# Direct comparison of the first two chunks of edges with target rows broadcast by DMA, in a graph network with layer norm

## The diff under test

Chunks 0 and 1 are no longer spread by TensorE. Each one's row of 1,000 integer targets is broadcast by DMA to all 128 partitions, into `y_wide`, the memory of `y_rows`, which gets three partitions more; VectorE compares it with the integer columns `targets`. The loads of `targets_by_chunk` go to ScalarE's DMA queue. On SyncE's queue come row 0, the target columns, the edges of chunk 0, row 1, and the edges of chunks 1 to 3. The spreads begin with chunk 2, and TensorE issues them behind the sums of chunk 0. ScalarE sets the firsts of chunks 0 and 1 before it rounds the parts; VectorE matches chunk 0 before it makes its side of the parts, and chunk 1 right after.

```diff
--- before.py
+++ after.py
@@ -72,6 +72,7 @@
 RANGES_CHUNK, REACH_CHUNK, NEED_CHUNK = 5, 16, 19
 TOP_EXP = 127 + 62
 WARM_UP = 8
+DIRECT = 2
 NORM_OPS = 16
 HOISTED = 2
 AWAKE = 4
@@ -185,7 +186,8 @@
         h1_hi, h1_lo = sb("h1_hi", [128, 2, HALVES, GROUP], F32R), sb("h1_lo", [128, 2, HALVES, GROUP], F32R)
         h2_hi, h2_lo = sb("h2_hi", [128, 2, HALVES, GROUP], F32R), sb("h2_lo", [128, 2, HALVES, GROUP], F32R)
         yT = sb("yT", [128, 2, GROUP])
-        y_rows = sb("y_rows", [NODES_P, RING, NODES_J, NODE_DIM])
+        y_wide = sb("y_wide", [128, RING, NODES_J, NODE_DIM])
+        y_rows = y_wide[0:NODES_P, :, :, :]
         stats = sb("stats", [NODES_P, RING, NODES_J, 6])
         n_stat = NORM_BATCH * NODES_J
         st = sb("st", [NODES_P, 8, n_stat])
@@ -216,6 +218,9 @@
         targets_hi = within(h2_lo_flat, CHUNK * EDGE_TILE, 128, (CHUNK * EDGE_TILE,))
 
         halves = [slice(n * HALF * EDGE_TILE, (n + 1) * HALF * EDGE_TILE) for n in range(2)]
+        row_len = CHUNK * EDGE_TILE
+        row_wide = [within(y_wide[:].rearrange("p g j c -> p (g j c)"), c * row_len, 128, (row_len,)).bitcast(I32)
+                    for c in range(DIRECT)]
         min_row, max_row = within(x_flat, 0, 1, (tiles,)), within(x_flat, tiles, 1, (tiles,))
         below, above = (within(x_flat, (2 + k * (IN_FLIGHT - 1)) * tiles, 1, (IN_FLIGHT - 1, tiles))
                         for k in range(2))
@@ -257,6 +262,7 @@
         bottom_rounded, top_rounded = sem("bottom_rounded"), sem("top_rounded")
         parts_ready, selected, spread, matched = sem("parts_ready"), sem("selected"), sem("spread"), sem("matched")
         firsts_set, cols_ready = sem("firsts_set"), sem("cols_ready")
+        row_landed = [sem(f"row_landed{c}") for c in range(DIRECT)]
         summed, sums_stored = sem("summed"), sem("sums_stored")
         spare_chosen, rows_ready, copied_out = sem("spare_chosen"), sem("rows_ready"), sem("copied_out")
         scattered = [sem(f"scattered{u}") for u in range(CHUNK)]
@@ -307,8 +313,11 @@
 
         @block.sync
         def _(sp):
-            for at in (0, LO_ROWS):
-                sp.dma_start(targets_by_chunk[at:at + chunks, :, :], target_rows).then_inc(by_chunk_landed, 16)
+            def load_row(c):
+                sp.dma_start(row_wide[c], target_rows[c:c + 1, :, :].rearrange("c u e -> c (u e)")
+                             .to_broadcast([128, CHUNK * EDGE_TILE])).then_inc(row_landed[c], 16)
+
+            load_row(0)
             sp.dma_start(targets[:], target_cols).then_inc(targets_landed, 16)
 
             def load_edges(c, k):
@@ -324,7 +333,10 @@
                              zeros[:, 0:zero_cols].rearrange("p (o z) -> p o z", o=1)
                              .to_broadcast([128, 2, zero_cols])).then_inc(table_zeroed, 16)
 
-            for c in range(4):
+            load_edges(0, 0)
+            for c in range(1, DIRECT):
+                load_row(c)
+            for c in range(1, 4):
                 load_edges(c, c)
             sp.wait_ge(w1e_cleared, 1)
             for dst, src in ((w1x_raw[:], W1[0:NODE_DIM, :]),
@@ -563,7 +575,7 @@
             def spread_half(c, b, n):
 
                 if n == 0:
-                    pe.wait_ge(selected, c + 1)
+                    pe.wait_ge(selected, c - DIRECT + 1)
                 half = slice(n * HALF * EDGE_TILE, (n + 1) * HALF * EDGE_TILE)
                 nc.tensor.matmul(t_row_ps[2 * b + n][0:EDGE_TILE, 0:HALF * EDGE_TILE], select[:, b, :],
                                  target_parts[:, half], start=True, stop=True).then_inc(spread, 1)
@@ -593,14 +605,15 @@
                                             start=True, stop=True)
                 last.then_inc(summed, 1)
 
-            for c in range(2):
+            for c in range(DIRECT):
+                sum_chunk(c, c % 2)
                 for n in range(2):
                     if c == 0:
                         pe.wait_ge(parts_ready, n + 1)
                     if c == 0 and n == 1:
                         pe.wait_ge(top_rounded, 1)
-                    spread_half(c, c, n)
-            for c in range(2 + PART_CHUNKS):
+                    spread_half(c + 2, c % 2, n)
+            for c in range(DIRECT, 2 + PART_CHUNKS):
                 spread_next(c, c % 2)
                 sum_chunk(c, c % 2)
                 if c == RANGES_CHUNK:
@@ -753,8 +766,8 @@
 
             def select_chunk(c, b):
 
-                if not isinstance(c, int) or c > 1:
-                    act.wait_ge(spread, 2 * c - 2)
+                if not isinstance(c, int) or c >= DIRECT + 2:
+                    act.wait_ge(spread, 2 * (c - DIRECT) - 2)
                 nc.scalar.activation(select[:, b, :], pick[:, bass.ds(c, 1)].to_broadcast([128, EDGE_TILE]),
                                      ACT.Copy).then_inc(selected, 1)
 
@@ -765,13 +778,18 @@
                     sums_ps[b][0:EDGE_TILE, 0:CHUNK * EDGE_COLS], ACT.Copy).then_inc(sums_stored, 1)
 
 
+            for at in (0, LO_ROWS):
+                act.dma_start(targets_by_chunk[at:at + chunks, :, :], target_rows).then_inc(by_chunk_landed, 16)
             act.wait_ge(ident_made, 2)
             nc.scalar.activation(silu_probe[:], ident[:, 0:1], ACT.Silu).then_inc(silu_loaded, 1)
 
             act.wait_ge(pick_made, 3)
-            select_chunk(0, 0)
-            select_chunk(1, 1)
+            select_chunk(2, 0)
+            select_chunk(3, 1)
             raw = targets_by_chunk.rearrange("p u e -> p (u e)")
+            act.wait_ge(firsts_made, 2)
+            set_firsts(0, 0)
+            set_firsts(1, 1)
             act.wait_ge(by_chunk_landed, 32)
             act.wait_ge(parts_cleared, 1)
             for n in range(2):
@@ -779,13 +797,10 @@
                                      raw[LO_ROWS:LO_ROWS + chunks, halves[n]], ACT.Copy).then_inc(bottom_rounded, 1)
             nc.scalar.activation(target_parts[0:chunks, halves[1]], raw[0:chunks, halves[1]], ACT.Copy)\
                 .then_inc(top_rounded, 1)
-            act.wait_ge(firsts_made, 2)
-            set_firsts(0, 0)
-            set_firsts(1, 1)
-            select_chunk(2, 0)
             for c in range(4):
                 set_firsts(c + 2, (c + 2) % 4)
-                select_chunk(c + 3, 1 - c % 2)
+                if c + 3 >= DIRECT + 2:
+                    select_chunk(c + 3, 1 - c % 2)
                 store_sums(c, c % 2)
             with act.Fori(1, chunks // 4) as i:
                 for k in range(4):
@@ -908,19 +923,6 @@
         @block.vector
         def _(dve):
 
-            dve.wait_ge(by_chunk_landed, 32)
-            top, bottom = slice(0, chunks), slice(LO_ROWS, LO_ROWS + chunks)
-            raw = targets_by_chunk.rearrange("p u e -> p (u e)")
-            dve.wait_ge(parts_cleared, 1)
-            nc.vector.tensor_copy(target_parts[top, halves[0]], raw[top, halves[0]])
-            for n in range(2):
-                dve.wait_ge(bottom_rounded, n + 1)
-                nc.vector.tensor_tensor(target_parts[bottom, halves[n]], raw[bottom, halves[n]],
-                                        targets_hi[bottom, halves[n]].bitcast(F32), ALU.subtract).then_inc(parts_ready, 1)
-            dve.wait_ge(targets_landed, 16)
-            nc.vector.tensor_copy(t_col, targets[:]).then_inc(cols_ready, 1)
-            dve.wait_ge(cols_ready, 1)
-
             def choose_spare(c, n):
 
                 tiles_of = bass.ds(c * CHUNK, n * CHUNK)
@@ -940,11 +942,16 @@
 
             def match_half(c, b, n):
 
-                dve.wait_ge(spread, 2 * c + n + 1)
+                if isinstance(c, int) and c < DIRECT:
+                    if n == 0:
+                        dve.wait_ge(row_landed[c], 16)
+                    row, col = row_wide[c][0:EDGE_TILE, halves[n]], targets
+                else:
+                    dve.wait_ge(spread, 2 * (c - DIRECT) + n + 1)
+                    row, col = t_row_ps[2 * b + n][0:EDGE_TILE, 0:HALF * EDGE_TILE], t_col
                 nc.vector.tensor_tensor(
-                    match[b][:, n * HALF:(n + 1) * HALF, :],
-                    t_row_ps[2 * b + n][0:EDGE_TILE, 0:HALF * EDGE_TILE].rearrange("p (u e) -> p u e", u=HALF),
-                    t_col[:, bass.ds(c * CHUNK, CHUNK)][:, n * HALF:(n + 1) * HALF]
+                    match[b][:, n * HALF:(n + 1) * HALF, :], row.rearrange("p (u e) -> p u e", u=HALF),
+                    col[:, bass.ds(c * CHUNK, CHUNK)][:, n * HALF:(n + 1) * HALF]
                     .rearrange("p (u o) -> p u o", o=1).to_broadcast([EDGE_TILE, HALF, EDGE_TILE]),
                     ALU.is_equal).then_inc(matched, 1)
 
@@ -989,13 +996,25 @@
                     ins = nc.vector.tensor_scalar(tiles_needed[:], bank[6][0:1, 0:groups], 1.0, None, ALU.max)
                 ins.then_inc(dve_setup, 1)
 
+            dve.wait_ge(targets_landed, 16)
             match_chunk(0, 0)
+            dve.wait_ge(by_chunk_landed, 32)
+            top, bottom = slice(0, chunks), slice(LO_ROWS, LO_ROWS + chunks)
```

(11 more changed lines are left out.)

## The program it belongs to

```python
# x [100000, 128], dst sorted [50000], edge_attr_48 [50000, 48], HID = 256
agg_edge = segment_sum(edge_attr, dst, num_segments=N_NODES)
collected = concatenate([x, agg_edge], axis=1)
h = silu(collected @ W1 + b1)
h = silu(h @ W2 + b2)
delta_u = h @ W3 + b3
out = layernorm(x + (x + delta_u))
```

## The kernel as it stood

| | |
|---|---|
| median of 3 runs | 1537.83 us (1537.38 to 1540.05) |
| profiled execution, its own time | 1538.73 us |
| its span | 1536.9 us |
| TensorE busy (matmul) | 1519.5 us, 99% of the span |
| VectorE, ScalarE, GpSimd busy | 1380.3, 1334.9, 937.3 us |
| TensorE's share of the chain that ended last | 98% |
| granted TensorE clock | 0.998 |

### One profiled run, no edit

One profiled execution on the slowest core, in us unless ns is written; L12 is line 12 of the kernel. 1 busy time (PEld: TensorE's weight loads), 2 busy tenths in 40 slices (PEclk: granted clock), 3 DMA queues, 4 the chain that ended last, 5 costly groups with the idle time before them and its releaser, 6 DMA issues.

```text
span 1536.9 us, 34086 instructions
## 1 busy us (share of the span) xinstructions
PE 1519.5 (99%) x7760; PEld 1292.3 (84%) x7760; DVE 1380.3 (90%) x3583; ACT 1334.9 (87%) x2162; POOL 937.3 (61%) x567
## 2 busy tenths in 40 slices
PE   8999999999999999999999999999999999999996
PEld 8998888888888888888888888888888888888885
DVE  6666899999999999999999999999999999899997
ACT  3337899999999999999999999999999999999997
POOL 5337788778878877887887888788777300000003
PEclk9999999999999999999999999999999999999999
DMA  9964355555555555555555555555545433333332
GB/s 302 334 187 83 57 96 98 93 101 93 99 94 100 93 97 94 102 94 97 94 100 93 100 93 101 93 99 93 101 92 100 88 92 82 90 84 91 83 84 81
DMA packets 339212, 163.16 MB, mean 106 GB/s; under 512 B 273410, under 2 KB 306400, under 8 KB 339180
## 3 DMA queue, kind: packets, MB, share of 16 engines
q1 hardware_dynamic: 172635, 152.02, 37.1%
q0 software_dynamic: 166400, 10.51, 13.5%
q10 hardware_dynamic: 145, 0.26, 0.0%
HBM read 81.66 MB, written 80.19 MB: 105 GB/s over the span
## 4 chain that ended last, share of the span: by engine, by line
PE 98%; DVE 1%; ACT 0%; DMA 0%; issue 0%; SPq 0%; DVEq 0%; ACTq 0%
PE bank L679 12%; PE bank L680 12%; PE bank L681 12%; PE l_both L651 6%; PE l_both L643 6%; PE l_both L652 6%; PE bank L664 6%; PE l_both L644 6%; PE bank L663 6%; PE l_both L645 6%; PE bank L665 6%; PE bank L692 6%; PE bank L592 5%; PE bank L726 3%; PE l_both L568 1%; PE bank L568 1%
## 5 line engine op out<-in xcount | busy, mean ns | idle before, releaser
L523 POOL DMA_INDIRECT node_sums<-sums_out,rows_out x400 | 843.2, 2108 | 218.5 <-issue 212.1
L1094 DVE TENSOR_TENSOR h_lo<-h,h_hi 128x500 fp32r<-128x500 f32 x400 | 270.0, 691 | 54.9 <-ACT h_hi L823 53.5
L680 PE MATMUL bank<-h_lo,w_hi 128*128 128x500 f32 x800 | 311.2, 389 | 0.0
L679 PE MATMUL bank<-h_hi,w_hi 128*128 128x500 f32 x800 | 311.2, 389 | 0.0
L681 PE MATMUL bank<-h_hi,w_lo 128*128 128x500 f32 x800 | 310.6, 388 | 0.0
L818 ACT ACTIVATE h<-bank,b_col 128x500 f32<-128x500 f32 x400 | 269.9, 675 | 39.0 <-PE bank L681 34.2
L1167 DVE TENSOR_TENSOR h_lo<-h,h_hi 128x1000 fp32r<-128x1000 f32 x200 | 240.9, 1205 | 27.3 <-ACT h_hi L864 22.7
L823 ACT ACTIVATE h_hi<-h 128x500 fp32r<-128x500 f32 x400 | 249.3, 623 | 17.9 <-ACT h L818 4.2
L855 ACT ACTIVATE h<-l_both 128x1000 f32<-128x1000 f32 x200 | 201.8, 1009 | 56.0 <-PE l_both L652 48.1
L864 ACT ACTIVATE h_hi<-h 128x1000 fp32r<-128x1000 f32 x200 | 207.2, 1036 | 2.5
L1138 DVE TENSOR_SCALAR out_rows<-y_rows,mean,rstd 125x128 f32<-125x128 f32 x573 | 200.7, 411 | 0.0
(11 more groups left out here) (126 smaller groups left out, 2870.6 us busy)
## 6 DMA issues: line engine op xcount, KB each, us to landing
x_in<-xT SPq DMA_DIRECT2D x200, 250.0 KB, 4.7
out<-out_rows SPq DMA_DIRECT2D x192, 250.0 KB
node_sums<-out_rows SPq DMA_DIRECT2D x30, 625.0 KB, 8.2
agg_in<-node_sums SPq DMA_DIRECT2D x200, 93.8 KB
edges<-edge_rows SPq DMA_DIRECT2D x50, 196.0 KB, 6.2
node_sums<-sums_out,rows_out POOLq DMA_INDIRECT x400, 4.4
out<-y_rows SPq DMA_DIRECT2D x7, 240.0 KB
yT<-target_rows SPq DMA_DIRECT2D x2, 195.3 KB
```

The lines of the kernel that those rows point to most:

```text
L523: nc.gpsimd.indirect_dma_start(table, bass.IndirectOffsetOnAxis(ap=rows_out[:, b, u:u + 1], axis=0), sums_out[:, b, u, :], None, bounds_ch ...
L679: nc.tensor.matmul(o, w2_hi[:, t, cols], h1_hi[:, d, t, :], start=(t == 0), stop=False)
L680: nc.tensor.matmul(o, w2_hi[:, t, cols], h1_lo[:, d, t, :], start=False, stop=False)
L1094: nc.vector.tensor_tensor(h2_lo[:, d, m, :], h2[:, m, :], h2_hi[:, d, m, :].bitcast(F32), ALU.subtract).then_inc(h2_lo_ready, 1)
```

## A guess before measuring

Loads bound the opening, TensorE the rest at 2.2 us a chunk; chunk 2's sums up to 2.9 us late (17.2 against 14.3), taken as +2.4 us and carried to the end: 1540.2 us, range 1538.0 to 1542.5.

## On the chip

Change in run time: +0.5%.

The changed kernel takes 1545.61 us (median of 6, 1544.63 to 1546.37), the kernel before in the same sessions 1537.53 us: ratio 1.005, interval 1.0037 to 1.0063, so 8.1 us slower. The profiled execution took 1545.93 us, its span is 1544.1 us.

The account below looks back on a forecast made before the run.

Parts of the forecast that it names:

- the prediction's own chain: Opening, loads through ScalarE and VectorE to TensorE: sums of chunk 2 at about 17.2 against 14.3, up to 2.9 us late.
- large packets may flow better: Broadcast loads in the opening: reason for taking +2.4 us where the delay was up to 2.9 us.
- last step: TensorE in the opening: match of chunk 2 until 17.1, then the second spread, sums of chunk 2 at about 17.2.
- the price of the bytes: Loads ahead of chunk 1's edges: two row broadcasts, 1.02 MB, cost 2.5 to 3.4 us; edges land at 11.3 to 12.2.
- ScalarE's chain behind them: After chunk 1's edges: firsts until about 11.9, rounding 13.0, subtraction 13.7, match of chunk 1 14.9, of chunk 2 17.1.
- its sums may begin near 8.5: Chunk 0 on TensorE: its match starts without the rounded parts, so sums may begin near 8.5 instead of 9.9.
- each later chunk keeps its 2.2 us: TensorE from chunk 0 on: a chunk costs 2.2 us, two spreads and sixteen passes of sums, unchanged for later chunks.
- the opening is carried to the end: Edge and node stages on TensorE: what the opening gains or loses should arrive unchanged at the end.

## Review

### Why the prediction was wrong

The prediction said 1540.2 us, within 1538.0 to 1542.5; the changed kernel took 1545.61, 8.1 us more than before in place of 2.4.

**The main cause.** The loads in front of the first two chunks land too late for TensorE. The target columns landed at 9.87 us in place of 7.80 and the edges of chunk 1 at 12.21 in place of 8.83; TensorE idled 5.06 us, its granted clock fell to 0.50 meanwhile, and it ran at half rate from the first sums at 11.19 until past 22 us. The loads were taken alone: with only the new loads in the old kernel it took 1543.4 us, 5.8 of the 8.1, some passes at half rate in it. With TensorE kept busy by products that nobody reads, the changed kernel took 1543.7, 1.9 less (3.0 less at the end of the edge stage in the traces), and its sums ran at full rate. A third part is ScalarE's new order: with the rounding put back ahead of the wait for the edges of chunk 1, the changed kernel took 1542.8; in that run the clock also returned earlier, which is in this number. With both remedies it took 1541.4. The parts overlap, since a shorter idle time, a shorter slow stretch and an earlier match pay for the same microseconds.

**The sum, put beside the traces.** The last sums of the edge stage began 7.5 us later than before. 2.9 of these the prediction's own chain gave (sums of chunk 2 at 17.2 in place of 14.3); it took 0.5 off because large packets may flow better, which no run shows. 1.6 more are what these sums were late at full rate too: they began at 18.84 where TensorE was kept busy, by a later landing and a last step that was too short (both below). The half rate is the remaining 3.0, the largest term that was missing.

**Right: the price of the bytes.** The edges of chunk 1 were to land at 11.3 to 12.2 us, behind 1.02 MB of broadcasts; they landed at 12.21, from 8.83. Some of this is luck: with the loads of targets by chunk put back ahead of row 0 they landed at 11.30, so 0.9 of the 3.4 us go with that move, which the prediction had not priced.

**Right but for its last step: ScalarE's chain behind them.** Rounding until 13.0, subtractions until 13.7, match of chunk 1 until 14.9, match of chunk 2 until 17.1; in the trace 13.6, 14.4, 15.7 and 17.9, each 0.6 to 0.8 later, 0.5 of it because I took the middle of the landing times. Rounding before the firsts, at full clock, won 1.6 us in the trace: this chain is real. The last step was too short: I put the sums of chunk 2 0.1 us behind their match, but between the sums of chunks 1 and 2 TensorE has two chunks to spread. With TensorE kept busy it took 2.75 us from one to the other (16.09 to 18.84), where I had 2.3 from the end of the match of chunk 1.

**Wrong: "its sums may begin near 8.5".** The match of chunk 0 needs the target columns as well as the row, and they stood behind 500 KB of row 0 in the same queue, beside a second queue with 390 KB. They landed at 9.87 in place of 7.8; the sums began at 11.19, later than the 9.90 of before. I priced what the broadcast does to the edges of chunk 1 and not what it does to the load right behind it. The match itself was left out too: it takes 1.27 us, so that even with the columns at 7.80 the sums could not begin before 9.1.

**Wrong, the step that failed: "each later chunk keeps its 2.2 us".** Every TensorE term of the sum is priced at the full rate, over a gap that my own figures held: the warm-up ended by 6.5 us and the first sums were to come at 8.5. In the kernel before, the spreads of chunks 0 and 1 (at 6.6 and 7.5 us) stood in that gap and kept the engine at work; the change takes them away. The sums of chunks 0 and 1 then took 3.60 us each in place of 1.84, and chunk 2, forecast for 17.2, began at 20.92. The rows of before could have told:

```profile
4.52 1.06 PE L561 MATMUL l_both<-ident 128*128 128x128 f32 x4
5.37 1.06 PE L561 MATMUL bank<-ident 128*128 128x128 f32 x4
```

Four warm-up passes of 128 columns started every 0.85 us, 0.21 us a pass, where a pass of the sums with 98 columns took 0.11. So the warm-up ended at half rate, and the full rate was reached only under the spreads. (Where more such passes were added, the later ones took 0.61 us for four.) The Trainium skill, "TensorE: Matmul & The Clock Gate", section "Part 1: The HAM clock gate", says that the throttled clock is the default and that activity releases the engine from it. The traces agree: 0.50 was granted when TensorE came back from 5.06 us of idling, and the same sums took 1.85 us where it was kept busy.

**Right: the opening is carried to the end.** From the last sums of the edges to the end of the span it took 1420.3 to 1420.7 us in all ten traces.

**Wrong: the small move was not looked at.** The loads of targets by chunk went to another engine's queue, and I priced that at nothing. In the old kernel alone, with no broadcast, it made them land at 7.98 in place of 5.24 us and cost 4.2 us, 2.8 of them with TensorE kept busy by added products. In the changed kernel it is hidden: undone there, 1545.2 us, since the rounding waits for the edges.

### What to carry to other kernels

When a change takes work off TensorE near the start, draw the engine's own timeline with the work gone: a gap of a few microseconds costs its length and then the half rate behind it, and some products without a reader may fill it cheaply. Look also at whether the warm-up had reached the full rate when the gap begins; here it often had not. A load moved to a second queue starts no earlier if it already stood first; it then shares with everything that it was ahead of, so put what the first compute waits for alone at the head, and price a broadcast by what stands right behind it. To judge an opening, go by medians: a trace shows one run, and the runs of one kernel lay up to 3.4 us apart. Everything behind the opening took the same time within 0.4 us in ten traces of ten kernels, so that such differences lie in the opening too is likely, though no kernel was traced twice.

### What the runs showed of the hardware

- With the same warm-up passes from 2.65 us on, the full rate came at different moments: four passes took 0.70 us at 5.38 in one run, and still 1.06 at 7.08 in another. Where the work stopped at 6.43 with the last four at 1.06, the next passes, 2.93 and 3.84 us later, were at half rate (two spreads in 1.37 us).
- Idle times of 3.72 and 5.06 us after passes at the higher rate were followed by passes at half rate (sums of 3.35 and 3.60 us); idle times of 0.5 to 1.2 us left the rate as it was.
- The slow stretch had no fixed length: counted from the first sums it lasted some 11.5 us in the changed kernel (from 11.19) and some 5.5 us in one nearly the same (from 11.00).
- The granted clock column showed 1.00 in the kernel with all the loads of the change while its spreads took 1.03 and 1.17 us in place of 0.62 and 0.69, and in the kernel with the queue move alone while its sums took 3.44 and 3.10 in place of 1.84. In both no pass ahead of these had run at full rate; durations decide where the two differ.
- Two loads of 195 KB, issued at the same moment, landed at 5.24 us at the head of one queue and at 7.98 us in a queue of their own beside a busy one.
